# A language-model tower on one core: where ScalarE splits the gate weights, relative to the gate activations

**Profiler page.** The page is one execution under the profiler, slowest core; times in us unless marked ns, Lnnn a source line. Parts: engine busy times, 40 slices in busy tenths (PEclk is TensorE's granted clock), DMA queues, the critical chain, the costliest instruction groups (busy, mean ns, idle before and its releaser), DMA issues.

```text
span 144.9 us, 2530 instructions
## 1 busy us (share of the span) xinstructions
PE 136.6 (94%) x913; PEld 127.6 (88%) x913; DVE 121.6 (84%) x187; ACT 102.3 (71%) x177; POOL 3.4 (2%) x14
## 2 busy tenths in 40 slices
PE   7999999999997999999999999999999999999760
PEld 2977786779997999999999999999999999999650
DVE  2969995889979999999999999999999999722260
ACT  3249728669999987789998889886976788222340
POOL 2000400020000000000000000000000000000000
PEclk9999999999999999999999999999999999999999
DMA  3998999995398888899998999999989940277187
GB/s 98 415 430 342 402 418 429 434 413 218 98 375 330 361 289 326 325 326 354 398 351 348 343 303 396 393 347 381 360 289 344 362 189 0 81 235 255 49 289 254
DMA packets 9067, 44.76 MB, mean 309 GB/s; under 512 B 848, under 2 KB 4960, under 8 KB 5472
## 3 DMA queue, kind: packets, MB, share of 16 engines
q1 hardware_dynamic: 8912, 44.58, 81.0%
q10 hardware_dynamic: 144, 0.02, 0.1%
HBM read 40.41 MB, written 4.19 MB: 308 GB/s over the span
## 4 chain that ended last, share of the span: by engine, by line
PE 80%; ACT 10%; issue 3%; DVE 2%; DVEq 0%; ACTq 0%
PE ps_gu L844 35%; PE ps_acc L876 11%; PE ps_x L876 10%; ACT slot_hi L335 4%; PE ps_gu L890 3%; PE ps_t L855 3%; PE ps_gu L747 3%; PE ps_acc L701 2%; PE ps_t L890 2%; ACT interT_hi L357 2%; PE ps_acc L765 1%; PE ps_acc L722 1%; PE ps_x L722 1%; DVE slot_lo L465 1%; PE ps_gu L710 1%
## 5 line engine op out<-in xcount | busy, mean ns | idle before, releaser
L335 ACT ACTIVATE slot_hi<-raw 128x704 fp32r<-128x704 f32 x64 | 46.8, 786 | 2.4 <-DMA raw<-gate_up 2.3
L465 DVE TENSOR_TENSOR slot_lo<-raw,slot_hi 128x1408 fp32r<-128x1408 f32 x26 | 41.0, 1617 | 0.0
L844 PE MATMUL ps_gu<-slot_hi,x1T_hi 128*128 128x352 f32 x120 | 39.8, 331 | 0.9 <-DVE slot_lo L465 0.8
L844 PE MATMUL ps_gu<-slot_lo,x1T_hi 128*128 128x352 f32 x120 | 38.9, 324 | 0.0
L844 PE MATMUL ps_gu<-slot_hi,x1T_lo 128*128 128x352 f32 x120 | 38.8, 323 | 0.0
L456 DVE TENSOR_TENSOR slot_lo<-raw,slot_hi 128x816 fp32r<-128x816 f32 (+3 forms) x32 | 26.0, 884 | 0.0
L337 ACT ACTIVATE slot_hi<-raw 128x816 fp32r<-128x816 f32 (+3 forms) x32 | 23.0, 783 | 3.9 <-PE ps_acc L876 2.4
L844 PEld LDWEIGHTS ps_gu<-slot_hi,x1T_hi 128*128 128x128 f32 x120 | 22.6, 188 | 1.4 <-issue 1.3
L844 PEld LDWEIGHTS ps_gu<-slot_lo,x1T_hi 128*128 128x128 f32 x120 | 22.6, 188 | 0.0
L844 PEld LDWEIGHTS ps_gu<-slot_hi,x1T_lo 128*128 128x128 f32 x120 | 22.6, 188 | 0.0
L876 PE MATMUL ps_acc<-slot_hi,interT_hi 128*128 128x272 f32 x44 | 12.8, 292 | 0.0
(11 more groups left out here) (177 smaller groups left out, 219.8 us busy)
## 6 DMA issues: line engine op xcount, KB each, us to landing
raw<-gate_up SPq DMA_DIRECT2D x16, 1408.0 KB, 8.5
raw<-down_left SPq DMA_DIRECT2D x4, 1496.0 KB, 8.9
raw<-down_right SPq DMA_DIRECT2D x4, 1320.0 KB, 8.2
raw<-wqkvT SPq DMA_DIRECT2D x3, 1024.0 KB, 8.7
out<-raw SPq DMA_DIRECT2D x4, 544.0 KB, 3.5
raw<-projT SPq DMA_DIRECT2D x2, 512.0 KB, 4.3
wo<-woT SPq DMA_DIRECT2D x1, 1024.0 KB, 13.6
out<-raw SPq DMA_DIRECT2D x2, 480.0 KB, 3.1
```

The lines of the kernel that those rows point to most:

```text
L335: act.activation(gate_part(slot_hi, u)[:, k, :, 0:HALF], gate_raw(u, k), ACT.Copy).then_inc(hi_done, 1)
L465: dve.tensor_tensor(slot_lo[:, u % SPLIT, 0:GATE_COLS].rearrange("p (c n) -> p c n", n=HALF + EXPERTS)[:, 2 * k:2 * k + 4, 0:HALF], raw[:, ...
L844: ins = pe.matmul(ps_gu[:, 2 * (u % 2) + g, 0:HALF], x[:, c], w[:, c, g, 0:HALF], start=(c == 0 and n == 0), stop=(c == DC - 1 and n == 2))
```

**Timings so far.**

| what | value |
| --- | --- |
| time, median of 3 runs | 147.38 us (146.76 to 147.56) |
| time of the profiled execution | 146.54 us |
| its span | 144.9 us |
| TensorE (PE) busy | 136.6 us, 94% |
| VectorE (DVE) busy | 121.6 us, 84% |
| ScalarE (ACT) busy | 102.3 us, 71% |
| start of gate units 3, 4, 5, 6 in the chain of waits | 44.26, 48.76, 53.45, 57.77 us |
| start of gate units 7, 8, 9 | 61.96, 66.15, 70.36 us |
| residual's matmuls ahead of unit 5, of unit 6 | 0.25 us, 0.22 us |
| VectorE in the first down units, 99.60 to 116.40 us | busy 16.80 of 16.80 us |

**Computes.**

```python
h = _L0_tok_ref(x, ...)                    # embedding, RMS norm, projection, RMS norm
h = h + _L0_attn_ref(_layernorm(h), ...)   # one attention layer
h = h + _L0_ffn_ref(_layernorm(h), ...)

# _L0_ffn_ref: 8 experts, hidden 512, inner 704, the best two by routing
for e in range(E):
    gate_up = x @ w_gate_up[e].T
    g, u = jnp.split(gate_up, 2, axis=1)
    inter = jax.nn.silu(g) * u
    out = out + inter @ w_down[e].T * comb[:, e:e + 1]
```

**Patch.** In the loop over gate units, the first chunk of unit u+3 is still split in the turn of unit u, but the other three are those of unit u+2 in place of u+3; the first chunk moves to the end of the turn. The residual's high part moves from the turn of unit 0 to that of unit 6, its low part from unit 2 to unit 7, and its matmuls from behind units 4 and 5 to behind units 9 and 10. The low parts of gate unit 3 are taken in four subtractions, as those of units 0 to 2, in place of two double ones.

```diff
+        RESIDUAL_SPLIT, RESIDUAL_AT = 6, (9, 10)
...
+        WIDE_FROM = SPLIT + 1
+
         def lo_count(u, k):
-            wide = min(max(u - SPLIT, 0), GATES - SPLIT)
-            if SPLIT <= u < GATES:
-                return DC * SPLIT + DC // 2 * wide + k // 2 + 1
+            wide = min(max(u - WIDE_FROM, 0), GATES - WIDE_FROM)
+            if WIDE_FROM <= u < GATES:
+                return DC * WIDE_FROM + DC // 2 * wide + k // 2 + 1
             return DC * (u - wide) + DC // 2 * wide + k + 1
...
             for u in range(GATES):
                 silu_of(u)
-                if u == 0:
-                    split_hi(2, 2)
-                    split_hi(2, 3)
+                if u == RESIDUAL_SPLIT:
                     act.wait_ge(h2_ready, 2)
                     act.activation(h2_hi, h2[:], ACT.Copy).then_inc(h2_hi_ready, 1)
-                split_hi(u + SPLIT, 0)
+                if u == 1:
+                    split_hi(u + 2, 0)
                 if u > 0:
+                    split_hi(u + 2, 1)
                     interT_hi_of(u - 1)
-                for k in range(1, DC):
-                    split_hi(u + SPLIT, k)
+                split_hi(u + 2, 2)
+                split_hi(u + 2, 3)
+                if u > 0:
+                    split_hi(u + 3, 0)
             interT_hi_of(GATES - 1)
+            for k in range(1, DC):
+                split_hi(GATES + 2, k)
...
             for u in range(GATES):
                 inter_of(u)
-                if u == 2:
+                if u == RESIDUAL_SPLIT + 1:
                     dve.wait_ge(h2_hi_ready, 1)
                     dve.tensor_tensor(h2_lo, h2[:], h2_hi.bitcast(F32), ALU.subtract).then_inc(h2_lo_ready, 1)
-                for k in range(0, DC, 1 if u + 2 < SPLIT or u + 2 >= GATES else 2):
-                    if SPLIT <= u + 2 < GATES:
+                for k in range(0, DC, 2 if WIDE_FROM <= u + 2 < GATES else 1):
+                    if WIDE_FROM <= u + 2 < GATES:
                         split_lo_two(u + 2, k)
                     else:
                         split_lo(u + 2, k)
...
-                if u in (4, 5):
-                    residual(u - 4)
+                if u in RESIDUAL_AT:
+                    residual(RESIDUAL_AT.index(u))
```

**Forecast.** TensorE was taken as close to its limit from 44.26 us on, leaving gains only ahead of that, at unit 3's start. Gains of 0.84 and 0.3 less 0.2 made 0.9 us: 146.5 us forecast, range 145.9 to 147.3.

**Outcome.** Change in run time: -1.0%.

The changed kernel takes 145.97 us (median of 6 runs, 145.14 to 146.16); the kernel before, on the same chip, took 147.36 us (146.76 to 147.75). The ratio is 0.9897 with a 95% interval of 0.986 to 0.9934: 1.0% faster. On 147.38 us that is a gain of 1.5 us (1.0 to 2.1), where 0.9 was forecast. In these runs single executions of one kernel lie up to about 1 us apart.

What follows compares the result with a forecast made beforehand.

Steps and rivals of the forecast that it cites:

- the sum: Whole kernel: 0.84 us before unit 3, plus 0.3 us in units 3 and 4, less a 0.2 us stall, gains 0.9 us.
- its first term: Before unit 3: TensorE's idle 0.84 us goes.
- its second: Units 3 and 4: 0.3 us won of the 0.5 us they take more than later units.
- its third: Unit 7: the residual's low part meets a busy VectorE and may stall TensorE by 0.2 us.
- ScalarE is late with the activation of unit 1: Gate start: unit 1's activation starts only at 41.42 us; TensorE left near 38.8; the change lets it run near 38.9.
- time can only be won ahead of 44.26 us: From 44.26 us on TensorE is busy 17.62 of 17.70 us, so gains come only earlier, where unit 3 starts.
- the 0.84 us in front of unit 3 go: Unit 3: its halved first subtraction ends near 42.7 us, before TensorE asks at 43.4, so the 0.84 us idle goes.
- about 0.3 of the 0.5 us in units 3 and 4 is won: Units 3 and 4 take 0.5 us more than later ones, after VectorE's residual low part; 0.3 us is won.
- the residual's low part would stall TensorE by 0.2 us at unit 7: Unit 7: the moved operation meets VectorE busy 37.08 of 37.64 us and may stall TensorE by 0.2 us.
- VectorE alone allows about 0.6 us: Down units: VectorE, never idle there, can follow TensorE's earlier start by little more than its saved 0.63 us; allows 0.6 to 1.2.
- the four subtractions cost 0.14 us and matter for the first start: Unit 3: four subtractions cost about 0.14 us more than the 3.15 us of two, but the first is half as long.
- ScalarE with a lead of one chunk might make loads late and the kernel slower: Several units: buffers free about 1 us later, loads land late, TensorE waits: 148.3 us; slower by over 0.5% given 0.07.

**Why the prediction found the right place and too small a gain.**

The main cause of the 1.0% is that VectorE's subtractions hold TensorE no longer in front of gate unit 3, and by only 0.07 us in front of unit 4. VectorE reached unit 4's subtractions 10.62 us after the first gate activation and reaches them after 9.29 us now; unit 11 starts 1.29 us earlier. In both kernels unit 4 starts 1.76 or 1.77 us behind that point (12.38 and 11.06 us after the first activation). Of VectorE's 1.33 us, 0.85 come from the activation of unit 1, which no longer waits on ScalarE behind the residual's high part and unit 3's four chunks (0.77 us idle, and a slow hand-over), 0.60 from the residual's low part, which left this stretch, and the two extra subtractions take 0.14 back. With ScalarE's order changed alone the kernel took 146.35 us (ratio 0.9935) and unit 11 started 0.86 us earlier.

The step that failed is the sum, 0.84 + 0.3 - 0.2 = 0.9 us. By the chain of waits its first term was right (unit 3 starts 0.85 us earlier, 7.88 to 7.03 us after the first activation), its second was 0.48 in place of 0.3, and its third was 0 in place of 0.2: 1.33 us, of which 1.29 are left at unit 11.

- That ScalarE is late with the activation of unit 1: right. The activation was put near 38.9 us; it came 2.56 us after the first, which is 38.94 us in the time of the kernel before.
- That time can only be won ahead of 44.26 us, as TensorE is busy 17.62 of 17.70 us behind it: not so, and the prediction's own sum goes against it. By the chain of waits 0.48 us came from behind that point. Busy time hid it: of the hold in front of unit 4 only 0.07 us are shown as idle.
- That the 0.84 us in front of unit 3 go: right. But the idle time that a row shows isn't all that a hold costs. Counted at its first matmul, unit 3 moved by 1.09 us (7.88 to 6.79 us after the first activation), since a unit that isn't held starts 0.24 us ahead of the modelled end of the transposes; the chain of waits starts such a unit at that end and so shows 0.85. The other 0.24 us were part of the next term.
- That about 0.3 of the 0.5 us in units 3 and 4 is won: too small. Without the residual's matmuls the two gaps in the chain were 4.50 and 4.44 us, and are 4.21 and 4.25 us now. The excess was not work of VectorE spread over two units: it was the part of unit 3's hold that is not shown (0.24 us) and a second hold in front of unit 4 (0.07 us idle and 0.24 not shown), 0.55 us together. Of that 0.07 us are left: unit 4 now starts 4.27 us after unit 3, and unit 5 4.18 us after unit 4. With the residual's low part alone moved, the second hold went (unit 4 starts 12.08 us after the first activation) and the first stayed (unit 3 at 7.88).
- That the residual's low part would stall TensorE by 0.2 us at unit 7: wrong, but it was close. These are VectorE's rows in the changed kernel, and TensorE's in front of unit 9:

```profile
66.87 0.68 DVE L675 TENSOR_TENSOR interT_lo<-h,interT_hi 128x512 fp32r<-128x512 f32 x1
67.47 3.15 DVE L475 TENSOR_TENSOR slot_lo<-raw,slot_hi 128x1408 fp32r<-128x1408 f32 x2
...
69.05 0.49 PE L865 MATMUL ps_t<-ident,qkvT 128*128 128x128 f32 x3
69.29 0.41 PE L854 MATMUL ps_gu<-slot_hi,x1T_hi 128*128 128x352 f32 x1
```

  Unit 9 starts 0.24 us behind the start of the transposes, so nothing holds it, and the 1.76 us that a held unit needs from the start of its subtractions would have allowed 69.23 us: 0.06 us to spare. VectorE's turn takes 4.03 us there (46.63 to 50.66 us in its timeline) and TensorE's 4.18 us on average from unit 4 to unit 9, so by unit 9 VectorE had regained about 0.7 us, a little more than the 0.60 us that this costs.
- That VectorE alone allows about 0.6 us, as it is busy all the time in the down units: wrong twice. The 0.63 us counted its idle time saved and the 0.14 us added, and left out the 0.60 us of the residual that leave the crowded stretch; and a VectorE with no idle time in the down units was not a limit there. TensorE was busy 16.85 of 16.85 us in that stretch after, as it was 16.80 of 16.80 before, and the whole gain passed through.
- That the four subtractions cost 0.14 us and matter for the first start: right. The Trainium skill, page "VectorE: DVE Perf Modes", section "The TRN2 errata — SBUF-src ops pay a fixed extra latency per instruction", has (N+151)/0.96 ns for a float32 addition of two tensors; an estimate by it is 891 ns for 704 columns and 1624 ns for 1408. The trace agrees for these subtractions: 882 and 1618 ns. Two operations of 704 are thus longer than one of 1408, though the four cost less than their lengths say, as each starts ahead of the recorded end of the one before it (3.29 us for four, 3.15 for two). With the four subtractions alone the kernel was slower, 147.61 us, ratio 1.0037 (1.001 to 1.0065), and the wait went from unit 3 to unit 4 (0.94 us). With the rest of the change in place, keeping two double subtractions cost 0.21 us at unit 11.
- That ScalarE with a lead of one chunk might make loads late and the kernel slower: it did not. In the changed kernel no gate load is waited for from 36 to 62 us, where ScalarE waited 1.3 us for such loads before, and the transfer share stays at 0.91 to 0.95.

The forecast was 146.5 us, range 145.9 to 147.3. The range missed as its terms did, and narrowly: 147.38 times the ratio is 145.86 us, just under the low end of 145.9, while the median of 145.97 us itself lies inside. The three parts don't add: alone they give 0.86, 0.76 and -0.14 us at unit 11, together 1.29. With the order put back in the whole change, 0.94 us of the 1.29 stayed (146.15 us, ratio 0.9926), so the order is the largest single part but only 0.35 us of it isn't to be had by the two others. Whether the short lead of ScalarE is worth anything after unit 5 was not tried by itself; apart from the residual's matmuls, which lie ahead of units 5 and 6 in the one and 10 and 11 in the other, the two kernels keep their distance within 0.1 us between units 5 and 16.

**What to carry to other kernels.**

Follow a wait back through the engines until one has no idle time left, and count what that engine has to do before the place that waits: an operation that can be done later, such as the residual's low part, is as good there as idle time removed. Making the piece that is waited for smaller only moves the wait to the next place, unless the engine behind it has been relieved as well. To compare two executions whose starts differ, count both from an event just ahead of the change. A busy share near 1.00 on the engine that waits doesn't show that nothing is to be won there: compare the distances between the starts of like units.

**What the runs showed of the hardware.**

A hold on TensorE costs more than the idle time in its row. When the operands are ready, the next unit's first matmul starts 0.24 us ahead of the modelled end of the transposes (at 44.13 us, against 44.37), and a hold that ends within that time shows no idle time at all. With the order and the residual changed and two double subtractions kept, unit 3 had no idle time in front of it, yet started 0.24 us later than in the whole change (7.03 against 6.79 us after the first activation). So the length of a hold is better taken from the starts: a unit that nothing held started 0.24 or 0.25 us after the three transposes did, and the held unit 3 of the kernel before 1.33 us after them (42.93 to 44.26). The granted clock was 1.00 in all these stretches, so it had no part in it.

Back-to-back subtractions on VectorE overlap in their records: four of 704 columns, of 0.88 us each, took 3.29 us, and two of 1408, of 1.62 us each, took 3.15 us.
